# Read-out of a gated recurrent layer: PSUM copied by ScalarE and the cell's part added by GpSimd in place of VectorE, and a wait of its own for each memset

### What is the reference?

```python
def _L0_ffn_ref(x, wf, uf, bf, wi, ui, bi, wc, uc, bc, wo, uo, bo, in_c):
    ...
    c_final, _ = lax.scan(step, c0, x)
    h = jnp.tanh(jnp.einsum('tbi,oi->tbo', x, wo) + c_final @ uo.T + bo)
    return h
...
x = x + _L0_ffn_ref(_layernorm(x, axis=-1), ...)
x = x + _L1_attn_ref(_layernorm(x, axis=-1), ...)
```

### What does the change do?

VectorE's add_cell is gone. ScalarE copies each product from PSUM to ROT (copy_out), GpSimd adds CU in place in SBUF, and ScalarE takes Tanh as before; copy_out of chunk i+2 stands behind Tanh of chunk i in ScalarE's order. TensorE may write a PSUM bank again once the copy is done, where it waited for the add before. The semaphore zeroed is split in three. The M2 memset stands ahead of the read-out in GpSimd's order, and the memset of VP and the ones in it stand between the power over the first four columns of RS and that over the other 28. The engines start the attention without waiting for all memsets: the transfers of the keys wait for KM, VectorE for M2, and ScalarE for VP just before it copies the first values.

```diff
@@ block.sync
+            sp.wait_ge(km_zero, GROUPS)
             for gr in range(GROUPS):
                 spread_k(0, gr)
@@ block.gpsimd
+            g.memset(M2.bitcast(F32), 0.0).then_inc(m2_zero, 1)
             for c in range(CHUNKS):
                 rstd_scan(c)
...
+            pool.wait_ge(cu_cp, 1)
+            for i in range(CHUNKS):
+                h = ROT[:, i % 2 * 512:(i % 2 + 1) * 512].rearrange("p (b s) -> p b s", b=2)
+                pool.wait_ge(ro_cp, i + 1)
+                g.tensor_tensor(h, h, CU.unsqueeze(1).broadcast_to([P, 2, S]), ALU.add).then_inc(ro_add, 1)
+
             pool.wait_ge(ro_mm, CHUNKS)
             for gr in range(GROUPS):
-                g.memset(KM[gr].bitcast(F32), 0.0).then_inc(zeroed, 1)
-            g.memset(M2.bitcast(F32), 0.0).then_inc(zeroed, 1)
-            pool.wait_ge(ro_add, CHUNKS)
-            g.memset(VP[:, :], 0.0).then_inc(zeroed, 1)
-            pool.wait_ge(zeroed, 6)
-            for p in range(2):
-                g.memset(VPB[p][:, :, :, HD:HD + 1], 1.0).then_inc(zeroed, 1)
+                g.memset(KM[gr].bitcast(F32), 0.0).then_inc(km_zero, 1)
 
             pool.wait_ge(t_var, 1)
             g.tensor_scalar(RS[:, :], MV[:, TILES:], EPS, None, ALU.add).then_inc(t_rs, 1)
             pool.wait_ge(t_rs, 1)
-            for cols in (slice(0, 4), slice(4, TILES)):
-                g.tensor_tensor(RS[:, cols], RS[:, cols], EPST[:, cols], ALU.pow).then_inc(t_rstd, 1)
+            g.tensor_tensor(RS[:, 0:4], RS[:, 0:4], EPST[:, 0:4], ALU.pow).then_inc(t_rstd, 1)
+            pool.wait_ge(ro_add, CHUNKS)
+            g.memset(VP[:, :], 0.0).then_inc(vp_zero, 1)
+            pool.wait_ge(vp_zero, 1)
+            for p in range(2):
+                g.memset(VPB[p][:, :, :, HD:HD + 1], 1.0).then_inc(vp_zero, 1)
+            g.tensor_tensor(RS[:, 4:TILES], RS[:, 4:TILES], EPST[:, 4:TILES], ALU.pow).then_inc(t_rstd, 1)
@@ block.scalar
-            with act.Fori(0, CHUNKS // 2) as k:
-
-                for p in range(2):
-                    act.wait_ge(ro_add, 2 * k + p + 1)
-                    h = ROT[:, p * 512:(p + 1) * 512]
-                    s.activation(h, h, ACT.Tanh, bias=VEC[:, 3:4]).then_inc(ro_tanh, 1)
-
+
+            def copy_out(i):
+                h = ROT[:, i % 2 * 512:(i % 2 + 1) * 512]
+                act.wait_ge(ro_mm, i + 1)
+                if i >= 2:
+                    act.wait_ge(ro_tr, i)
+                s.activation(h, PAB[i % 2][:, :], ACT.Copy).then_inc(ro_cp, 1)
+
+            def tanh_out(i):
+                h = ROT[:, i % 2 * 512:(i % 2 + 1) * 512]
+                act.wait_ge(ro_add, i + 1)
+                s.activation(h, h, ACT.Tanh, bias=VEC[:, 3:4]).then_inc(ro_tanh, 1)
+
+            copy_out(0)
+            copy_out(1)
+            for i in range(CHUNKS):
+                tanh_out(i)
+                if i + 2 < CHUNKS:
+                    copy_out(i + 2)
...
-            act.wait_ge(zeroed, 8)
+            act.wait_ge(ro_mm, CHUNKS)
             split_sequence(0)
             hi_slots(0, 0)
+            act.wait_ge(vp_zero, 3)
             values(0, 0)
@@ block.tensor, read_out(i, p)
                 if isinstance(i, int) and i < 2:
                     pe.wait_ge(cu_cp, 1)
                 else:
-                    pe.wait_ge(ro_add, i - 1)
+                    pe.wait_ge(ro_cp, i - 1)
...
-            pe.wait_ge(zeroed, 8)
+            pe.wait_ge(ro_cp, CHUNKS)
+            pe.wait_ge(ro_x, CHUNKS)
             pe.wait_ge(qk_split, 12)
             transpose_sequence(0)
@@ block.vector
-            def add_cell(i, p):
-                dve.wait_ge(ro_mm, i + 1)
-                if not (isinstance(i, int) and i < 2):
-                    dve.wait_ge(ro_tr, i)
-                v.tensor_tensor(ROT[:, p * 512:(p + 1) * 512].rearrange("p (b s) -> p b s", b=2),
-                                PAB[p][:, :].rearrange("p (b s) -> p b s", b=2),
-                                CU.unsqueeze(1).broadcast_to([P, 2, S]), ALU.add).then_inc(ro_add, 1)
-
...
-            dve.wait_ge(cu_cp, 1)
-            add_cell(0, 0)
-            add_cell(1, 1)
             add_out(0, 0)
             with dve.Fori(0, CHUNKS // 2 - 1) as k:
                 for p in range(2):
-                    add_cell(2 * k + p + 2, p)
                     out_stats(2 * k + p)
                     add_out(2 * k + p + 1, 1 - p)
...
-            dve.wait_ge(zeroed, 8)
+            dve.wait_ge(m2_zero, 1)
             dve.wait_ge(qk_split, 12)
```

More of the change, by code:

```diff
@@ L182, in two_layers @@
         cu_cp = sem("cu_cp")
-        ro_mm, ro_add, ro_tanh, ro_tr, ro_x = (sem(n) for n in ("ro_mm", "ro_add", "ro_tanh", "ro_tr", "ro_x"))
+        ro_mm, ro_cp, ro_add, ro_tanh, ro_tr, ro_x = (sem(n) for n in ("ro_mm", "ro_cp", "ro_add", "ro_tanh", "ro_tr", "ro_x"))
         t_norm, t_tr, t_hi, t_lo, v_mm, v_cp = (sem(n) for n in ("t_norm", "t_tr", "t_hi", "t_lo", "v_mm", "v_cp"))
-        zeroed = sem("zeroed")
+        km_zero, m2_zero, vp_zero = sem("km_zero"), sem("m2_zero"), sem("vp_zero")
         km = [sem(f"km{g}") for g in range(GROUPS)]
```

### What does the profiler show before the change?

One profiled execution on the slowest core, in us unless ns is written; L12 is line 12 of the kernel. 1 busy time (PEld: TensorE's weight loads), 2 busy tenths in 40 slices (PEclk: granted clock), 3 DMA queues, 4 the chain that ended last, 5 costly groups with the idle time before them and its releaser, 6 DMA issues.

```text
span 1038.5 us, 21503 instructions
## 1 busy us (share of the span) xinstructions
PE 961.7 (93%) x5656; PEld 748.9 (72%) x5656; DVE 811.5 (78%) x1838; ACT 564.7 (54%) x967; POOL 615.9 (59%) x726
## 2 busy tenths in 40 slices
PE   3777599999999999769999999999999999999998
PEld 2564467777777777558777777778778777777786
DVE  5776588888888888767968968888779689689664
ACT  0553266566656565356556546556555565565554
POOL 7210666667677666376656655665656565566565
PEclk9999699999999999879999999999999999999999
DMA  9000011111111111033343343343343343433432
GB/s 352 36 0 1 15 27 28 29 27 29 27 29 27 29 26 30 6 104 119 108 127 122 98 143 121 102 146 114 121 137 111 114 133 114 123 121 102 153 129 63
DMA packets 65003, 89.32 MB, mean 86 GB/s; under 512 B 13104, under 2 KB 31664, under 8 KB 64688
## 3 DMA queue, kind: packets, MB, share of 16 engines
q1 hardware_dynamic: 64944, 88.73, 27.7%
HBM read 77.15 MB, written 3.15 MB: 77 GB/s over the span
## 4 chain that ended last, share of the span: by engine, by line
PE 35%; POOL 29%; issue 23%; DVE 6%; ACT 2%; DMA 2%; DVEq 1%; POOLq 1%; SPq 1%; ACTq 0%
POOL PRX L467 9%; POOL HID L467 9%; POOL WL L467 9%; PE PS L865 3%; PE PT L888 3%; PE PB L903 2%; PE PT L890 2%; PE PA L686 2%; PE PB L917 1%; PE PS L853 1%; PE PA L688 1%; PE PS L854 1%; PE PA L687 1%; PE PS L867 1%; PE PT L686 1%
## 5 line engine op out<-in xcount | busy, mean ns | idle before, releaser
L1472 DVE TENSOR_TENSOR BUF<-PS,CWB 128x512 f32<-128x512 f32 x256 | 175.6, 686 | 105.4 <-ACT PS L628 60.4
L1477 DVE TENSOR_TENSOR BUF<-BUF,PT 128x512 f32<-128x512 f32 x264 | 181.5, 688 | 16.6 <-POOL WL L467 3.9
L628 ACT ACTIVATE PS<-PS 128x512 f32<-128x512 f32 x256 | 149.0, 582 | 77.2 <-PE PS L688 76.9
L467 POOL TENSOR_TENSOR WL<-BUF,WH 128x512 fp32r<-128x512 f32 x88 | 115.8, 1316 | 103.1 <-ACT WH L635 102.9
L467 POOL TENSOR_TENSOR PRX<-BUF,PRX 128x512 fp32r<-128x512 f32 x88 | 114.0, 1295 | 66.1 <-ACT PRX L635 66.0
L467 POOL TENSOR_TENSOR HID<-BUF,HID 128x512 fp32r<-128x512 f32 x88 | 113.8, 1293 | 59.3 <-ACT HID L635 58.3
L1264 DVE TENSOR_REDUCE MX<-PS 128x2 f32<-128x512 f32 (+1 forms) x192 | 128.4, 687 | 8.0 <-PE PS L854 5.4
L686 PE MATMUL PS<-YHI,GUH 128*128 (+1 forms) x264 | 105.1, 398 | 7.7 <-DVE BUF L1477 7.1
L568 ACT ACTIVATE BUF<-PT 128x1536 f32<-128x1536 f32 x64 | 93.0, 1453 | 32.5 <-PE PT L890 32.5
L688 PE MATMUL PT<-YHI,GUL 128*128 (+1 forms) x264 | 105.1, 398 | 0.0
L688 PE MATMUL PS<-YHI,GUL 128*128 (+1 forms) x264 | 104.7, 397 | 0.0
(11 more groups left out here) (271 smaller groups left out, 2376.9 us busy)
## 6 DMA issues: line engine op xcount, KB each, us to landing
CWB<-CWD SPq DMA_DIRECT2D x512, 128.0 KB, 2.8
YLO<-YHI SPq DMA_DIRECT2D x256, 32.0 KB, 1.8
GUW<-gu SPq DMA_DIRECT2D x1, 4224.0 KB, 17.1
WD<-wd SPq DMA_DIRECT2D x1, 2112.0 KB, 21.7
X<-x SPq DMA_DIRECT2D x4, 512.0 KB, 5.8
out<-X SPq DMA_DIRECT2D x8, 256.0 KB, 2.8
CWD<-VP SPq DMA_DIRECT2D x16, 64.0 KB, 2.1
W<-small SPq DMA_DIRECT2D x1, 960.0 KB, 7.8
```

The costliest lines, as they stand in the source:

```text
L467: g.tensor_tensor(PRL[u % 3], PRF[u % 3], PRH[u % 3], ALU.subtract).then_inc(e_lo, 1)
L628: s.activation(EG[u % 3] if u < PAIRS else SHARED, EG[u % 3], ACT.Silu).then_inc(e_silu, 1)
L1472: v.tensor_tensor(SIL[u % 2], EG[u % 3], CW[u % SLOTS], ALU.mult).then_inc(e_act, 1)
L1477: v.tensor_tensor(PRF[u % 3], SIL[u % 2] if u < PAIRS else SHARED, EU[u % 3], ALU.mult).then_inc(e_prod, 1)
```

### How long did it take before?

| | |
|---|---|
| time, median of 3 runs | 1042.43 us (1040.41 to 1043.93) |
| profiled execution: time, span | 1040.56 us, 1038.5 us |
| granted TensorE clock, mean of the span | 0.978 |
| PE busy | 961.7 us (93%) |
| DVE busy | 811.5 us (78%) |
| POOL busy | 615.9 us (59%) |
| ACT busy | 564.7 us (54%) |
| first Tanh of the read-out starts | at 94.70 us |
| first normalisation of the attention starts | at 114.05 us |

### What was expected?

The read-out's chain over eight chunks was taken to count in full: 1.25 us at the start, 5.7 for six periods, -0.6 and -0.6 at the end, 1.0 for memsets, together +6.7 us: 1049.0 us, in 1046.0 to 1052.5.

### Did it help?

Slower: a run takes 1.3% more time than it did.

The changed kernel takes 1054.58 us (median of 6 runs, 1052.26 to 1055.86) against 1041.42 us for the kernel before (median of 6, 1039.11 to 1043.93). The ratio is 1.0126, with a 95% interval of 1.0109 to 1.0142: it is slower by about 13 us, twice the 6.7 us that were forecast. The profiled execution has a span of 1052.7 us (before 1038.5) and a mean granted clock of 0.971 (before 0.978).

The account below looks back on a forecast made before the run.

Parts of the forecast that it names:

- That the read-out's length counts in full: Read-out: everything behind its chain over eight chunks waits for it, so the +6.7 us mostly lasts to the end.
- a ring of Tanh, transposes, product and copy: Read-out, ScalarE and TensorE: each period holds these four in series, 2.8 us a chunk in place of 1.84.
- The other outcome that the forecast named: Read-out: ScalarE does not hold the products back; VectorE's 1.5 us a chunk sets the pace, about 1041 us.
- That a period takes 2.8 us: Read-out, per chunk: 2.13 us from Tanh's start to the product's end, copy about 0.58, handovers 0.07.
- six periods grow by 5.7 us: Read-out, first to seventh Tanh: six periods of 2.8 us in place of 1.84 make 5.7 us.
- GpSimd's add was to delay the first Tanh by 1.25 us: Read-out's start: GpSimd's add, some 1.3 us, delays the first Tanh by about 1.25 us.
- The last Tanh was to come 0.6 us closer behind its forerunner: Read-out's end: the last Tanh comes 1.4 us behind its forerunner in place of 1.97, -0.6 us.
- VectorE without its backlog: Read-out's end: VectorE has no backlog left to work off, -0.6 us.
- 1.0 us for the later power over 28 columns: Attention's start: VP memset and ones between the powers bring GpSimd's first subtraction up to 1.5 us later, 1.0 counted.
- The sum: Whole kernel: 5.7 us for the read-out and 1.0 us for the memsets, together +6.7 us, most lasting to the end.

Follow-up runs that it names:

- a second set of runs: The changed kernel itself, unaltered, run once more against the kernel before: 1053.71 us against 1041.34, ratio 1.0124.

### Why the prediction had the direction and half of the size

**The main cause.** Between the products of a recurrent layer and the attention behind it, ScalarE now copies each product, GpSimd adds to it and ScalarE takes Tanh. In ScalarE's order the copy of chunk i+2 stands ahead of Tanh of chunk i+1, and in TensorE's order the product of i+2 stands behind the transposes of i. That closes a ring through both engines, 2.7 us a chunk at full clock against 1.84 before. With TensorE waiting in it, the granted clock fell from 1.00 to 0.50 before the second chunk was transposed, and from there a round of the ring took 3.7 us. The kernel became 13.2 us slower (1054.58 against 1041.42 us). With the ring left as it is and TensorE's gaps filled with unused products, the clock stayed at 1.00, a period took 2.71 us and the kernel 1048.1 us, 7.1 over its kernel before. With the product moved ahead of the transposes, a period took 2.04 us and the kernel 1044.6 us, 3.7 over. So about half of the loss is the longer ring, its first hand-over and a memset, as they are at full clock; the other half, 5 to 6 us, is the clock that the ring brought down.

**That the read-out's length counts in full: right to within 1.5 us.** From the copy of the cell's product to the first copy of the attention the stage grew by 12.13 us, and the medians by 13.2 (12.4 in a second set of runs). With the product ahead of the transposes it grew by 2.7 us and the kernel by 3.7, with TensorE's gaps filled by 6.7 and 7.1, with the read-out part of the change alone by 12.0 and 10.5.

**That the change closes a ring of Tanh, transposes, product and copy: right.** The chain of waits in the changed kernel is just that ring, and with the product moved out of it the periods fall nearly to those before. Over six periods the product's place in the ring costs 16.25 - 12.23 = 4.0 us at full clock, and the lost clock 21.27 - 16.25 = 5.0 us; the 1.2 us that are left (12.23 - 11.06) stay with the product outside the ring:

| first to seventh Tanh | us |
|---|---|
| before | 11.06 |
| changed | 21.27 |
| changed, TensorE's gaps filled | 16.25 |
| changed, product ahead of the transposes | 12.23 |

The other outcome that the forecast named, 1.5 us a chunk and about 1041 us if the ring did not hold, is not reached even with the product moved out: a period took 2.04 us and the kernel 1044.6 us, as the copy then waits for the transposes.

**That a period takes 2.8 us: the step that failed.** The terms of the sum were read from rows at a granted clock of 1.00: 2.13 us from Tanh to the end of the product, 0.58 for the copy. They hold at that clock: for the first period, 2.67 us, and for all periods of the filled kernel, 2.71. In the changed kernel TensorE was busy for only 1.36 us of the 4 us from 96 to 100 us, the clock fell, and from there the four transposes took 1.11 us in place of 0.66 and each product 0.43 in place of 0.23. That is 1.04 us more a period. The forecast made each period longer for TensorE without giving it more work, and did not ask what that would do to its clock. It had six periods grow by 5.7 us, and they grew by 10.2. The Trainium skill, "TensorE: Matmul & The Clock Gate", Part 1, describes a gate with these two levels whose default is the throttled one and which activity releases. The windows of the four kernels in the table agree: 1.00 throughout between the first Tanh and the seventh in three of them, and 0.50 in the changed one from 100 us on.

**The start and the tail.** GpSimd's add was to delay the first Tanh by 1.25 us, and did by 1.24. The last Tanh was to come 0.6 us closer behind its forerunner, and came 0.5 closer. VectorE without its backlog was to save 0.6 us at the end. It saved 0.55 in the filled kernel (4.31 against 4.86 us), but only 0.08 in the changed one, where the last transposes ran at half clock. So this term was lost to the clock as well.

**The memsets: the size about right, the mechanism wrong.** The forecast counted 1.0 us for the later power over 28 columns, which would hold up GpSimd's first subtraction. In the changed kernel that power ended at 132.35 us, and the first subtraction could not have started before 132.28 anyway, when ScalarE had written its input, so that it cost less than 0.1 us. What cost 1.26 us was the memset of VP itself: it stood beside VectorE's two normalisations, which took 1.87 us together in place of 0.60. With the memset held back until they were done they took 0.60 again, and then the power did come 0.7 us late. With the memset part alone put into the kernel before, the whole time did not change measurably (ratio 0.9999, 0.9985 to 1.0013), though the trace has the 1.28 us.

**The sum.** Leave the clock out, as the filled kernel does, and the stage grows by 6.7 us (29.77 against 23.09). That is the figure of the forecast, but in part by luck: the six periods grew by 5.2 us there and not by 5.7, and the 1.3 us of the memset, which the forecast did not have, came in place of 1.0 us for a wait that did not arise. The 5.4 us between this and the changed kernel's stage are the clock's. About 1 us is left up to the 13.2 us of the medians. It lies outside the read-out, and its cause is open: the expert stage, from its first hidden copy to its last, took 571.5 and 572.0 us in the two traces in which VectorE adds the cell's part, and 573.4 to 575.3 us in the six in which ScalarE and GpSimd do, with 575.3 and 574.4 in the two of the changed kernel itself. Whether that is chance or follows from the changed read-out no run here shows.

### What carries over to other kernels?

When a step moves to another engine, write down the order of each engine and look for a ring through two of them: here the mere place of the products in TensorE's order was worth some 9 us of the 13.2. Then ask of every ring that gets longer how busy TensorE still is in it, and price TensorE's links at both clocks; here the lower clock about doubled the loss. Zeroing that GpSimd does in its idle time is free only if nothing that VectorE runs beside it has to wait for it.

### What did the runs show of the hardware?

In the changed kernel the granted clock fell at 99.7 us after a short stretch of little work, not after a long pause: TensorE had waited 2.15 us, worked 1.36 us and was in a second wait, of 1.30 us. The clock stayed at 0.50 for the more than 20 us in which the ring went on. With the gaps filled, 2.90 us busy from 96 to 100 us, it stayed at 1.00. Added work of TensorE that nobody used made the kernel 5 to 6 us faster (7.1 us over the kernel before in place of 12.4 and 13.2). Once the read-out is over the clock falls in the other kernels too: in the kernel before it was granted 0.64 from 108 to 112 us and 0.50 from 112 to 128, so the attention begins at half clock with or without the change.

A memset of GpSimd held up a TENSOR_SCALAR of VectorE until its end. In the changed kernel the first normalisation took 1.80 us, to 127.43, beside a memset that ended at 127.35; with the read-out part alone a 128x32 operation took 1.28 us in place of 0.17 and ended 0.03 us behind the memset. In that second trace a SCALAR_TENSOR_TENSOR in the middle of the same memset took its usual 0.19 us, and in the changed kernel the statistics of four tiles took 0.87 us beside the memsets of the keys, as they took 0.86 with no memset beside them in the kernel before. So not every operation of VectorE is held. The Trainium skill, "SBUF — State Buffer", section "SBUF: two separate sides", tells of a port pair that VectorE and GpSimd share as an exclusive lock for a whole instruction, for some kinds of VectorE operation only; the times here agree with that.
